# A graph network's first gather: matrix build at three steps a turn instead of four, row splits behind the last round

## The edit

The matrix is built in three steps a turn instead of four, hence in turns 1 to 18 instead of 1 to 13, with one step left in the last. The folding follows it in program order on TensorE and ScalarE. VectorE's wait for the folded weights and the splits that stood in turns 24 and 25 now stand behind the last round.

```diff
-        TURNS = -(-len(STEPS) // 4) + 1
+        PER_TURN = 3
+        TURNS = -(-len(STEPS) // PER_TURN) + 1
...
-            return range(4 * (i - 1), min(4 * i, len(STEPS))) if i else ()
+            return range(PER_TURN * (i - 1), min(PER_TURN * i, len(STEPS))) if i else ()
...
                     new_x(i - FIRST_X)
-                    if i == FIRST_X + 2:
-                        ve.wait_ge(fo["out"], FOLDED)
-                    if i > FIRST_X + 2:
-                        third1(i - FIRST_X - 3)
-                    if i >= FIRST_X + 2:
-                        first_rest1(i - FIRST_X - 2)
             ch.link(ve.tensor_scalar(biasC[:, 0:D], biasA[:, 0:D], 1.0 / HALF, None, ALU.mult))
             rounds(0, D, "sum", beside_sum, turns=RI)
+            ve.wait_ge(fo["out"], FOLDED)
+            first_rest1(0)
+            third1(0)
+            first_rest1(1)
             third1(TI - 4)
```

## The computation

```python
h = jnp.maximum(_layernorm(x), 0.0)
hx = jnp.einsum('ni,rio->rno', h, weight)                  # layer 0: 8 relations
agg = segment_sum(hx[edge_type, src], dst)                 # the first gather
x = x + agg * 0.5**0.5 + h_bias + (h @ loop_weight) * 0.5**0.5
h = jnp.maximum(_layernorm(x), 0.0)
# layer 1: four graph steps and a last product, no nonlinearity but in the pooling,
# so that its weight matrices can be multiplied with each other beforehand
h1 = h @ W1_self + mean(h) @ W1_neigh + b1
h2 = h1 @ W2_self + segment_max(relu(h1 @ W2_pool + b2_pool)[src], dst) @ W2_neigh + b2
h3 = ((segment_sum(h2[src], dst) + h2) / (deg + 1)) @ W3_neigh + b3
x = x + ((h3 @ W4_self + mean(h3) @ W4_neigh + b4) @ W_fc + b_fc)
# layers 2 and 3: a weighted sum, and a sum scaled by degrees, over the same edges
```

## The kernel as it stood

| | |
|---|---|
| time, median of 3 (lowest, highest) | 2768.87 us (2765.17, 2770.3) |
| profiled execution, its span | 2770.66 us, 2768.8 us |
| granted TensorE clock, mean | 0.828 of full speed |
| TensorE, VectorE, GpSimd, ScalarE busy | 72%, 58%, 55%, 19% |
| first gather, first issue | 280.5 us |
| last add of the first gather | 851.4 us |

### One profiled run, no edit

The page is one execution under the profiler, slowest core; times in us unless marked ns, Lnnn a source line. Parts: engine busy times, 40 slices in busy tenths (PEclk is TensorE's granted clock), DMA queues, the critical chain, the costliest instruction groups (busy, mean ns, idle before and its releaser), DMA issues.

```text
span 2768.8 us, 32361 instructions
## 1 busy us (share of the span) xinstructions
PE 2002.0 (72%) x10926; PEld 1293.8 (47%) x10926; DVE 1615.6 (58%) x2953; ACT 537.4 (19%) x1100; POOL 1525.2 (55%) x1487
## 2 busy tenths in 40 slices
PE   4999355556725998934999999988999315645465
PEld 3555244444314876512444444435888204534354
DVE  8794666653356776045777777755022555665654
ACT  1344133321124433301101111111012010010100
POOL 0145777777774332257777777700012777777763
PEclk9999555558967999967999999999999557767787
DMA  4335666664437986357777777723333334444452
GB/s 133 121 141 178 175 170 165 169 168 148 142 105 236 333 286 219 129 153 213 227 230 223 224 219 225 223 67 128 99 102 103 97 105 149 124 150 136 141 129 87
DMA packets 245588, 454.98 MB, mean 164 GB/s; under 512 B 118029, under 2 KB 148245, under 8 KB 238642
## 3 DMA queue, kind: packets, MB, share of 16 engines
q0 software_dynamic: 88016, 283.11, 34.7%
q1 hardware_dynamic: 63646, 111.60, 12.0%
q10 hardware_dynamic: 93764, 58.28, 7.0%
HBM read 358.46 MB, written 94.48 MB: 164 GB/s over the span
## 4 chain that ended last, share of the span: by engine, by line
PE 31%; POOL 9%; DVE 6%; DMA 5%; issue 5%; DVEq 1%; ACT 0%; SPq 0%; ACTq 0%
PE ps_o L1387 15%; POOL G L795 9%; PE ps_o L1435 5%; DMA G<-table,idx 4%; PE ps_T L1367 3%; PE ps_T L1370 3%; PE ps_T L1435 2%; DVE acc L1769 2%; DVE H L2191 1%; DMA G<-table_hp,idx 1%; PE ps_o L1512 1%; DVE acc L1775 1%; PE ps_T L1512 1%; DVE acc L1810 1%; PE ps_m L1471 1%
## 5 line engine op out<-in xcount | busy, mean ns | idle before, releaser
L795 POOL DMA_INDIRECT G<-table,idx x832 | 848.2, 1019 | 259.9 <-issue 215.2
L1775 DVE TENSOR_TENSOR acc<-acc,G 128x256 f32 (+1 forms) x832 | 465.2, 559 | 307.5 <-DMA G<-table,idx 171.7
L795 POOL DMA_INDIRECT G<-table_hp,idx x416 | 444.5, 1068 | 165.2 <-issue 83.8
L1387 PE MATMUL ps_o<-x,wreg 128*128 128x512 bf16 x1875 | 410.0, 380 | 4.0 <-DVE x L2050 4.0
L1769 DVE SCALAR_TENSOR_TENSOR acc<-G,wt,acc 128x256 f32 x416 | 201.6, 485 | 219.5 <-DMA G<-table,idx 150.8
L1387 PEld LDWEIGHTS ps_o<-x,wreg 128*128 128x128 bf16 x1875 | 183.8, 98 | 234.1 <-issue 14.3
L1435 PE MATMUL ps_o<-acc,G 128*128 128x256 bf16 x1700 | 265.5, 274 | 0.0
L727 POOL DMA_INDIRECT table<-H,node_of x25 | 24.1, 964 | 316.6 <-ACT H L1128 316.3
L1522 PE MATMUL ps_m<-ident,H 128*128 128x128 f32 x50 | 14.1, 376 | 228.4 <-ACT H L1162 228.4
L1210 PE MATMUL ps_o<-wreg,tile_T 128*128 128x512 f32 x400 | 178.0, 595 | 0.0
L1435 PEld LDWEIGHTS ps_o<-acc,G 128*128 128x128 bf16 x1700 | 167.4, 98 | 20.3
(11 more groups left out here) (296 smaller groups left out, 2939.3 us busy)
## 6 DMA issues: line engine op xcount, KB each, us to landing
table<-G ACTq DMA_DIRECT2D x25, 1024.0 KB, 4.0
wreg<-adj_ranked SPq DMA_DIRECT2D x63, 384.0 KB, 4.5
G<-table,idx POOLq DMA_INDIRECT x832, 2.9
adj<-wreg ACTq DMA_DIRECT2D x13, 800.0 KB, 5.4
adj_ranked<-G SPq DMA_DIRECT2D x25, 416.0 KB, 6.8
G<-adj_ranked SPq DMA_DIRECT2D x25, 416.0 KB, 3.2
wreg<-adj_ranked SPq DMA_DIRECT2D x25, 416.0 KB, 5.8
adj<-acc ACTq DMA_DIRECT2D x12, 800.0 KB, 6.0
```

The source lines that it names most:

```text
L795: po.indirect_dma_start(out=gathered(width, h, u), out_offset=None, in_=table, in_offset=bass.IndirectOffsetOnAxis(ap=idx[:, kind, r:r + 1 ...
L1387: mm = pe.matmul(sum_bank(j, t)[:, :], piece_of(m, n, z - a)[:, b, (t - a) * P:(t - a + 1) * P], set_part(SETS[j][n - 1 - b], k), start=b ...
L1775: return ve.tensor_tensor(view[:, t, :], view[:, t, :], row, ALU.max if kind == "max" else ALU.add)
```

## Forecast, written ahead of the run

GpSimd's issue was taken to pace the first gather, with the later folding stopping VectorE in turn 23. The rounds would end near 942 us instead of 852, so 2769 + 90 = 2859 us, range 2842 to 2870.

## Timing with the edit

Slower: a run takes 3.2% more time than it did.

The kernel takes 2857.31 us (median of four runs, 2856.77 to 2861.26) against 2768.81 us before: 88.5 us more, a ratio of 1.0325 with a 95% interval of 1.0307 to 1.0343. The span of the profiled execution went from 2768.8 to 2855.2 us. Lines behind the change moved by one, so L1887 is the L1886 of before. In a line, the square bracket tells how long the engine stood idle before it and what ended the wait; "issue" means that it waited for nothing the profile shows.

A forecast was written before the change was run, and what follows sets the result against it.

The forecast's parts named there:

- a turn stays near 22 us: First gather during the matrix build: about 2 us of collisions per turn remain, so about 22 us a turn.
- hoped-for gain of at most 28 us: First gather: at best 13 turns times the 2.1 us above 20.1, 28 us, if collisions vanish.
- The folding of the weights starts near 686 us: ScalarE and TensorE behind the matrix build: folding starts at 686 us and ends near 880, before 593.2 to 788.1.
- VectorE's stop: Turn 23: VectorE arrives near 785 us and stands still some 95 us, GpSimd one ring of buffers later.
- From VectorE's release: Last turns of the gather: release to the end of the rounds should take 61 us, against 65 before.
- not 90: End of the rounds: near 942 us instead of 852, 90 us later, and all that follows moves with it.
- the 65 us taken for before: Kernel before, release to the end of the rounds: read as 853.3 - 788.4 = 65 us.
- the full ring: GpSimd's gather buffers, full at VectorE's release: shorten the stretch to the end of the rounds from 65 to 61 us.
- The row splits are a few us: Splits behind the last round: a few us, mostly beside the dense products.

The follow-up runs named there:

- one turn more: Kernel before with three steps in the first four turns, four in the next ten, so 14 matrix turns instead of 13, splits as before: 2778.72 us, ratio 1.0038.

## Afterwards

### Why the prediction was right

The prediction was 2859 us, slower; 2857.3 us was measured. The main cause is the one it named. Three steps a turn end the matrix build five turns later. The weights' folding stands behind that build, and in ScalarE's instruction order the first layernorm's square root stands behind the folding. VectorE needs that root in turn 23 of 26, so it waited 96.58 us instead of 4.90, and the gather with it. With three steps a turn alone the kernel took 2858.5 us; with the splits behind the last round alone it took 2775.1 us; with three of the square roots taken into the folding, all else as changed, it took 2816.5 us.

- *GpSimd's issue paces the gather, and a turn stays near 22 us, since gathers are lengthened with the steps and not with the turns.* Right in size: 21.95 us. The reason holds only in part, and the size doesn't follow from it: 2.1 us a turn in 13 turns, spread with the same steps over 52/3 = 17.3 turns, is 1.6 us a turn, hence 21.7 us. Beside the whole matrix build the gathers took 35.0 us more than 0.95 us each before, and 40.2 us after, for the same 52 steps. By the steps alone it would have stayed 35.0 us, by the turns alone it would be 46.7. In the later turns three steps cost what four did: one such turn lengthened three gathers (1.50, 1.73 and 1.86 us, together 2.2 us more), and the tenth turn before, with four steps, had them at 1.74, 1.73 and 1.46 us, together 2.1. Of the hoped-for gain of at most 28 us nothing came: turn 22 began at 764.2 us instead of 762.5.
- *The folding of the weights starts near 686 us, takes 195 and ends near 880.* It started at 688.9, took 191.5 and ended at 880.3. VectorE's stop was forecast at 95 us and was 96.6.
- *From VectorE's release, when the square root arrives, to the end of the rounds 61 us.* This term was mis-sized: it took 54.4 us. With all 16 buffers full, GpSimd had 32 gathers left to issue instead of 42; VectorE added two turns at one add every 0.64 us while GpSimd fetched the last two. The moved splits are not the cause: with the splits left in their turns, three steps a turn took 54.3 us for this stretch, and one turn more took 54.2. The rounds ended 83 us later and not 90. Of the error, 1.6 us are a reading slip (the 65 us taken for before end at a row behind a split, and the rounds themselves ended 63.4 us after the release); the other 5 are the full ring, sized at 4 us and worth 9.
- *The row splits are a few us and mostly beside the dense products.* A few us is right, beside them is not. In ScalarE's order the first of its splits, which now waits for one of VectorE's behind the last round, held the third group of rows to 937.8 us. Its last split ended about 22 us after the products began, instead of 14, it counted its first matrix block that much later, and GpSimd could fetch the fifth block of matrix rows only 24.6 us into the products instead of 16.8. Their first half (975 matmuls) took 128.0 us instead of 121.8, and 128.6 us with the later splits alone. These 6 us and the 7 us of the point above nearly cancel by luck, which makes the total look better than its terms.

On the order of work the Trainium skill, PSUM — Partial Sum Buffer, section Engine vs sequencer instructions, says that the "ScalarE/VectorE/GpSimdE queues are strict FIFO". The trace agrees: a square root with its input ready at 768.2 us ran at 880.4 us, and moved ahead in the program it ran at 768.1 us, as soon as its input was there.

### What to carry to other kernels

Spreading side work over more turns moves its end, so look at what stands behind it in each engine's order, and at the first instruction that another engine waits for. A small wait already there (4.90 us) says that the slack is spent. When a small operation is needed early, put it ahead of or within the long block on its engine; how much that gives is bounded by the next thing behind the same block, here 41 of 88 us. A term that is "beside" another stage is free only if it holds none of that stage's buffers.

### What the runs showed that was not expected

- Beside VectorE's one-hot operations, with both inputs in SBUF, some of GpSimd's indirect gathers take up to 1.90 us instead of 0.95. In the kernel before, all 44 gathers over 1.2 us of the matrix build lie beside a one-hot, and none of the 133 issued between the build's end and 760 us is longer than that. Their sum of extra time grew from 35.0 to 40.2 us when 52 steps went from 13 turns to 18, so it follows neither the steps alone nor the turns alone. The Trainium skill, SBUF — State Buffer, section Who interferes with whom, says that a VectorE instruction with two SBUF inputs contends with a GpSimd instruction that reads SBUF. The trace agrees in part: by that rule each one-hot could stop a gather, and of 85 gathers beside one-hots 41 stayed under 1.2 us. What decides wasn't tried.
- The same folding took 188.9, 191.5, 193.6, 194.9 and 197.3 us in five profiled executions, at a mean granted TensorE clock of 0.81 to 0.83 of full speed (0.83 in the two shortest, 0.81 in the longest). With the wait for it on the path, ten runs of the kernel with one turn more spread over 19 us; ten runs with the later splits alone, where VectorE waited 1.17 us in the profiled one, spread over 6.5 us. But the four runs of the changed kernel, which waits for the folding too, spread over 4.5 us, so the folding as the source of the spread is not shown.
